# Rounding of the last three inner tiles in both feed-forward blocks moved from VectorE to ScalarE

### Which function is being tuned?

```python
def act_quant(x):
    scale = 127.0 / jnp.clip(jnp.max(jnp.abs(x), axis=-1, keepdims=True), 1e-05)
    return jnp.clip(jnp.round(x * scale), -128, 127) / scale

h = jax.nn.silu(h)                       # first block, 1024 channels
return bit_linear(h, w2)

gate = jax.nn.silu(_bitlinear(x, w_gate))  # second block
up = _bitlinear(x, w_up)
return _bitlinear(gate * up, w_down)
```

### What was edited?

VectorE rounds only tiles 0 to 4 and signals `q_first`. ScalarE rounds tiles 5 to 7, once GpSimd has scaled them: one pass adds 1.5 x 2^23 in place in float32, a second pass, after a semaphore of its own, adds -1.5 x 2^23, writes bf16 and signals `q_ready`. TensorE, and the load of the next turn's input, wait for both signals. Two constants are set up once.

```diff
@@ setup on VectorE
+            V.memset(round_bias[:, 0:1], ROUND).then_inc(setup_dve, 1)
+            V.memset(round_bias[:, 1:2], -ROUND).then_inc(setup_dve, 1)
@@ next input, on the DMA queue's engine
                     sp.wait_ge(q_ready, 4 * PAIR)
+                    sp.wait_ge(q_first, 2 * PAIR)
                     load_x(i + 1)
@@ TensorE, first block (the second likewise, with PAIR * 1 and q_of(3, p))
                 for p in range(PAIR):
+                    pe.wait_ge(q_first, PAIR * 0 + p + 1)
                     pe.wait_ge(q_ready, q_of(1, p))
@@ ScalarE
+                def round_last(q, p):
+
+                    o, y = mid_bf(p, 5, HT)[:, DVE_TILES:], big8(p, 0)[:, DVE_TILES:]
+                    act.wait_ge(pool_scaled, PAIR * (q // 2) + p + 1)
+                    run(y, y, ACT.Identity, bias=round_bias[:, 0:1]).then_inc(q_lifted, 1)
+                    act.wait_ge(q_lifted, PAIR * (q // 2) + p + 1)
+                    run(o, y, ACT.Identity, bias=round_bias[:, 1:2]).then_inc(q_ready, 1)
...
-                copy_rows(1)
+                for p in range(PAIR):
+                    copy_rows(1, (p,))
+                    round_last(1, p)
                 load_ln_exp()
                 layer_norm(3)
...
+                round_last(3, 0)
                 copy_rows(3, (1,))
+                round_last(3, 1)
@@ VectorE, round_tiles
                     affine2(o[:, 0:n], y[:, 0:n], ROUND, ROUND, ALU.add, ALU.subtract).then_inc(q_first, 1)
-                    dve.wait_ge(pool_scaled, PAIR * (q // 2) + p + 1)
-                    affine2(o[:, n:HT], y[:, n:HT], ROUND, ROUND, ALU.add, ALU.subtract).then_inc(q_ready, 1)
```

More of the change, by code:

```diff
@@ L61 @@
 SETUP_POOL = 6
-SETUP_DVE = 6 + 5 + 2 + 15 + 1
+SETUP_DVE = 8 + 5 + 2 + 15 + 1
 DVE_TILES = 5
@@ L247, in build @@
         wy0 = sb("wy0", [P, PAIR * KT])
+        round_bias = sb("round_bias", [P, 2])
         bxc0 = sb("bxc0", [P, PAIR, NS]); s0 = sb("s0", [P, PAIR])
@@ L447, in build @@
         q_first = signal("q_first")
+        q_lifted = signal("q_lifted")
         q_ready = signal("q_ready")
@@ L1043, in turn_products @@
                 for p in range(PAIR):
+                    pe.wait_ge(q_first, PAIR * 1 + p + 1)
                     pe.wait_ge(q_ready, q_of(3, p))
@@ L1338, in _ @@
             V.memset(ones96[:, :], 1.0).then_inc(setup_dve, 1)
+            V.memset(round_bias[:, 0:1], ROUND).then_inc(setup_dve, 1)
+            V.memset(round_bias[:, 1:2], -ROUND).then_inc(setup_dve, 1)
             dve.wait_ge(raw_in, 16 * len(raw_w))
             raws = [big[:, n * raw_n:(n + 1) * raw_n] for n in range(len(raw_w))]
-            done = 6
+            done = 8
             dve.wait_ge(setup_dve, done)
@@ L1827, in _ @@
                                 pattern=[[-1, 32]], channel_multiplier=1).then_inc(setup_pool, 1)
-            pool.wait_ge(setup_dve, 11)
+            pool.wait_ge(setup_dve, 13)
             G.partition_all_reduce(wtot[:, :], wsum[:, :], P, RADD).then_inc(setup_pool, 1)
```

### What does the profiler show before the change?

One profiled execution on the slowest core, in us unless ns is written; L12 is line 12 of the kernel. 1 busy time (PEld: TensorE's weight loads), 2 busy tenths in 40 slices (PEclk: granted clock), 3 DMA queues, 4 the chain that ended last, 5 costly groups with the idle time before them and its releaser, 6 DMA issues.

```text
span 2638.8 us, 24318 instructions
## 1 busy us (share of the span) xinstructions
PE 2095.6 (79%) x8500; PEld 1138.2 (43%) x8500; DVE 2085.3 (79%) x2433; ACT 1314.3 (50%) x1882; POOL 1213.1 (46%) x567
## 2 busy tenths in 40 slices
PE   2998887778699887778779898677877988867786
PEld 0326663235333766223542376422453256643244
DVE  5865869996785586999688467899878748789977
ACT  0563356564265435655417544565443744456543
POOL 1220248992222025999222111799722212289952
PEclk9999898999899988899989998898989999889998
DMA  5200000000220000000022000000003100000000
GB/s 180 89 13 0 1 0 0 0 0 1 69 85 1 0 1 0 0 0 0 1 85 70 1 1 0 0 0 0 0 1 116 37 1 1 1 0 0 0 1 16
DMA packets 41072, 51.26 MB, mean 19 GB/s; under 512 B 9072, under 2 KB 32368, under 8 KB 40944
## 3 DMA queue, kind: packets, MB, share of 16 engines
q1 hardware_dynamic: 40944, 49.62, 6.1%
HBM read 26.25 MB, written 10.49 MB: 14 GB/s over the span
## 4 chain that ended last, share of the span: by engine, by line
PE 47%; DVE 25%; POOL 13%; ACT 7%; issue 6%; DMA 1%; SPq 0%; POOLq 0%; DVEq 0%; ACTq 0%
PE psum L691 13%; PE psum L955 12%; POOL big L1904 9%; PE psum L818 5%; POOL big L1893 4%; ACT big L1075 3%; PE psum L806 3%; PE psum L791 3%; DVE mid L1679 3%; PE psum L754 2%; ACT mid L1075 2%; DVE mid L1397 2%; PE psum L972 2%; DVE mid L1325 2%; DVE negmax L1507 2%
## 5 line engine op out<-in xcount | busy, mean ns | idle before, releaser
L955 PE MATMUL psum<-big,ident 128*128 128x512 f32 x992 | 520.1, 673 | 181.9 <-POOL big L1904 181.2
L1758 DVE TENSOR_TENSOR_SCAN big<-psum,b,big 128x512 f32<-128x512 f32 x512 | 615.7, 1275 | 11.9 <-ACT psum L1075 11.9
L1075 ACT ACTIVATE big<-psum 128x1024 f32<-128x1024 f32 (+2 forms) x592 | 447.7, 776 | 259.4 <-PE psum L806 145.1
L1904 POOL TENSOR_TENSOR big<-big 128x2048 f32<-128x2048 f32 x124 | 560.1, 4517 | 27.8 <-DVE big L1758 27.8
L1075 ACT ACTIVATE psum<-mid,aneg 128x512 f32<-128x512 f32 x512 | 353.6, 692 | 256.7 <-DVE big L1758 256.7
L955 PEld LDWEIGHTS psum<-big,ident 128*128 128x128 f32 x992 | 202.8, 214 | 456.6 <-POOL big L1904 234.5
L1507 DVE TENSOR_REDUCE negmax<-psum 128x1 f32<-128x512 f32 x512 | 318.6, 678 | 48.3 <-PE psum L791 47.2
L1893 POOL TENSOR_TENSOR big<-mid,big 128x512 f32<-128x512 f32 (+1 forms) x128 | 222.8, 1740 | 25.9 <-ACT big L1075 25.9
L791 PE MATMUL psum<-mid 96*128 96x512 bf16 x512 | 189.5, 391 | 34.8 <-DMA mid<-mid 23.9
L806 PE MATMUL psum<-mid 98*128 98x512 bf16 x512 | 181.9, 382 | 20.0 <-ACT big L1075 14.0
L1696 DVE TENSOR_TENSOR big<-mid,psum 128x1536 f32<-128x1536 f32 (+1 forms) x128 | 188.7, 1475 | 5.9 <-PE psum L934 5.7
(11 more groups left out here) (206 smaller groups left out, 3528.9 us busy)
## 6 DMA issues: line engine op xcount, KB each, us to landing
mid<-mid SPq DMA_DIRECT2D x192, 64.0 KB, 2.6
mid<-scratch SPq DMA_DIRECT2D x192, 64.0 KB, 2.2
scratch<-big SPq DMA_DIRECT2D x4, 1536.0 KB, 6.1
out<-hres SPq DMA_DIRECT2D x8, 513.0 KB, 6.8
big<-in_x SPq DMA_DIRECT2D x8, 512.0 KB, 4.6
big<-in_w SPq DMA_DIRECT2D x2, 1024.0 KB, 6.3
big<-in_wg SPq DMA_DIRECT2D x1, 1024.0 KB, 9.8
big<-in_wu SPq DMA_DIRECT2D x1, 1024.0 KB, 11.7
```

Source lines behind the costliest of these rows:

```text
L955: mm = nc.tensor.matmul(y_psum[:, c], ident[:, :], st(1, k)[:, c], start=(n == 0), stop=(n == NS - 1))
L1075: return nc.scalar.activation(o, a, func, **kw)
L1758: V.tensor_tensor_scan(st(0, k)[:, c], a_psum(DT * k + c), st(0, k)[:, c], b0[:, p, n, c:c + 1], ALU.mult, ALU.add).then_inc(scanned, 1)
L1904: G.tensor_tensor(st(1, k), st(0, k), c_row(k).unsqueeze(1).broadcast_to([P, DT, S]), ALU.mult).then_inc(hc_ready, 1)
```

### How long did it take before?

| what | value |
|---|---|
| median of three runs | 2632.63 us (2632.61 to 2637.04) |
| profiled execution, its own time | 2640.73 us |
| span in that profile | 2638.8 us |
| TensorE busy | 2095.6 us, 79% |
| VectorE busy | 2085.3 us, 79% |
| ScalarE busy | 1314.3 us, 50% |
| GpSimd busy | 1213.1 us, 46% |
| share of the chain that ended last: PE / DVE / POOL / ACT | 47% / 25% / 13% / 7% |

### What did the forecast say?

VectorE's work before the second sequence's down-projection matmuls was taken as the bound in both feed-forward blocks. Saving 1.75 us x 2 blocks x 4 turns = 14 us from 2632.6 us gave 2618.5 us, range 2609 to 2625 us.

### Faster or slower?

The edit hardly moved the run time (-0.41%).

| what | kernel before | changed kernel |
|---|---|---|
| median of 8 runs | 2637.99 us (2632.61 to 2645.01) | 2627.76 us (2624.15 to 2630.41) |
| ratio, 95% interval | 1 | 0.9959 (0.9945 to 0.9973) |
| profiled execution, its own time | 2640.73 us | 2630.41 us |
| span in that profile | 2638.8 us | 2628.6 us |
| VectorE busy | 2085.3 us | 2065.2 us |

The change is faster by 0.41%, 10.8 us; the two medians lie 10.2 us apart. Five runs of the kernel before were added to the first three, whose median was 2632.63 us; the median of the five is 2640.84 us.

The account below looks back on a forecast made before the run.

Parts of the forecast that it names:

- VectorE's shorter chain: Before the second sequence's down-projection matmuls in both feed-forward blocks: VectorE sets their start, 1.75 us earlier per block, 14 us in all.
- GpSimd holds VectorE: Second sequence's scaling, both blocks: VectorE stands still until GpSimd is done, still ending near 969.1 us; otherwise 28 us gain, 2605 us.
- ScalarE is not the last: Second sequence's rounding: ScalarE's two passes start at GpSimd's end and finish within 3.8 us, by 970.3 us, before VectorE.
- The rival of passes lasting 8 us: ScalarE's two passes last 8 us, second batch 0.8 us later in eight blocks, 2639 us; chance of slower 0.02.
- TensorE's clock: TensorE's matmul batches: the clock may shift a batch by a microsecond either way; no term in the sum.
- low start: The time of the kernel before from which the forecast gain of 14 us, 0.53%, was taken: 2632.6 us.

### Why the gain was 11 us and not 14, and why the time missed the range

The prediction was 2618.5 us (2609 to 2625), a gain of 14 us. Measured were 2627.76 us and a gain of 0.41%, 10.8 us. In what follows the first and the second batch are TensorE's 32 matmuls for the first and the second sequence of a turn, at the end of each of the eight feed-forward blocks.

The main cause of the gain is VectorE's shorter chain in front of the second sequence's matmuls. In the two profiles these start 13.3 us earlier in sum over eight blocks, counted from VectorE's first scaling, where the forecast had 14.0: VectorE's merged piece of 4.49 us became one of 2.83 us, so a rounding saved was worth 1.66 us there and not 1.75. Two steps of this part of the prediction hold:

- **GpSimd holds VectorE.** It was said that VectorE's scaling of the second sequence stands until GpSimd's is done, so that only one of the two saved roundings of 1.75 us counts. The scaling grew from 3.30 to 4.97 us and ended 2.69 us after GpSimd in both kernels. With GpSimd's operation cut to one column of each tile it took 2.82 us, with ScalarE's pass running beside it, and the kernel took 2604.62 us. The Trainium skill, page "SBUF — State Buffer", section "SBUF: two separate sides", has the rule: the port pair is an "exclusive lock, not a bandwidth split" between GpSimd and a VectorE operation with two inputs in SBUF. The traces agree: the scaling, which starts after GpSimd, ended 2.69 us behind it whether it began 0.61 us before GpSimd's end or 2.28 us, and VectorE's operation with one such input, the rounding, took 2.83 us beside GpSimd and without it.
- **ScalarE is not the last.** It was said that its two passes end within 3.8 us of GpSimd's end. They took 3.2 us, and VectorE's rounding ended 2.3 us later. The rival of passes lasting 8 us did not occur.

Two things failed, both in the size:

- **TensorE's clock was left out of the sum.** The prediction let it "shift a batch by a microsecond either way" and put nothing for it in the sum. It was no shift either way: with the whole change all second batches took 5.2 to 6.3 us in both of its profiles, where three of the kernel before took 3.69 us and five 5.2 to 6.1, and the stretch from their start to the last add grew by 10.0 us (9.2 in a second profile of the changed kernel). The first batch now starts earlier, runs at 2.4 GHz in 3.69 us instead of about 5.3 (seven of the eight blocks before), and leaves TensorE idle for 4.05 us instead of 2.4 to 2.6. In that gap the granted clock falls: in the second block of the second turn it was 0.76 in the gap and 0.60 in the second batch, against 1.00 and 1.00 before. Why the first batch now runs at full speed was not isolated: TensorE idles 0.27 us in front of it instead of 0.7 to 1.9, but one block before ran it in 3.69 us behind 1.94 us of idling, and there too the gap was 4.05 us and the second batch took 6.10. With the gap filled with matmuls the second batches took 3.69 us and the kernel 2616.98 us, 10.8 us less (13.5 by the ratios to the kernel before). The Trainium skill, page "TensorE: Matmul & The Clock Gate", section "What's actually happening", says that the low level is the default and activity lifts it; the filled gap agrees.
- **The forecast stood on a low start.** The 14 us were taken from 2632.63 us, the median of three runs. Eight runs of the same kernel gave 2637.99 us, fifteen others 2636.19 and eighteen others 2641.56. Of the 9.3 us between forecast and result 5.4 are this start. The three runs happened to lie low; this part of the miss is no fault of the mechanism.

What is settled and what is not: with the gap filled in both kernels (15 and 9 matmuls), so that all second batches take 3.69 us, the change is worth 0.9945, 14.5 us (12.6 us by the medians), and the two blocks changed one at a time bring 5.8 and 9.0 us, 14.8 together, against 10.8 for both at once. All of this fits VectorE's 13.3 us with 2 to 4 us taken back by the clock, but the intervals overlap, so the net loss to the clock is likely, not shown. Nor do the +10.0 us pass to the end in full: 7.0 us went away in stages that the change doesn't touch. A part of them is seen in the transposes of the token scales. Their group in the kernel before:

```profile
L754 PE MATMUL psum<-ident,tok 128*128 128x128 f32 (+1 forms) x640 | 114.5, 328 | 24.2 <-DVE tok L1432 14.8 <-DVE tok L1434 9.2
```

and in the changed kernel (busy us, mean ns of one, idle before):

```profile
L757 PE MATMUL psum<-ident,tok 128*128 128x128 f32 (+1 forms) x640 | 102.6, 305 | 25.2 <-DVE tok L1451 15.8 <-DVE tok L1453 9.2
```

They were busy 11.9 us less with the same work: 3.5 us of that between first scaling and second batch, and 8.4 us in the stages that make up the 7.0. But in the second profile of the changed kernel the group took 107.4 us, and only 3.6 us of the difference lay in these stages. That the stretch at the low level moved from these and the first batches to the second batches fits, but how much of the 7.0 us is this and how much is one execution's chance was not separated. Both profiled runs were slower than the medians of their kernels, by 2.7 us each.

### What carries over to other kernels?

When a chain is shortened in front of one engine, ask what the engine behind it does with the time: here TensorE finished its first batch sooner, idled 4 us instead of 2.4, and in most blocks ran the batch that mattered at a lower clock than before. If it idles in front of a batch on the path, try filling the gap with matmuls into a PSUM slot that the batch overwrites; here that was worth at least as much as the change itself, 10.8 us by the medians. And before taking work off VectorE ahead of an operation with two SBUF inputs, look whether GpSimd holds it there: about half of the saved time only made VectorE's scaling stand longer, 4.97 us instead of 3.30.

### What did the runs show of the hardware that was not expected?

A gap of about 4 us behind a first batch at full speed was followed by a second batch of 5.2 to 6.3 us in all sixteen blocks of the two whole-change profiles, and in the one block of the kernel before that had such a pair. A gap of 2.4 to 2.6 us behind a slow first batch (about 5.3 us) was followed by 3.69 us in three blocks of the kernel before and by 5.2 to 5.35 us in four. The three times of such a pair (first batch, gap, second batch) have to be read together, not the gap alone.

Filling TensorE's idle time also helped the kernel before, by 0.37% against 0.51% in the changed kernel, although only five of its eight second batches had run below full speed.
